# First attention: context, values and weight transposes multiplied by f16 parts instead of f32

### What is the reference?

```python
q = jnp.einsum('bpm,hmd->bphd', x, Q_w) + Q_b
k = jnp.einsum('bpm,hmd->bphd', x, K_w) + K_b
v = jnp.einsum('bpm,hmd->bphd', x, V_w) + V_b
logits = jnp.einsum('bqhd,bkhd->bhqk', q, k) / math.sqrt(D_HEAD)
logits = jnp.where(causal, NEG_MASK, logits)
scores = jax.nn.softmax(logits, axis=-1)
attn = jnp.einsum('bhqk,bkhd->bqhd', scores, v)
return jnp.einsum('bqhd,hdm->bqm', attn, O_w) + O_b
...
h = jax.nn.silu(_tlin(x, w1_w, w1_s)) * _tlin(x, w2_w, w2_s)
h = jax.nn.gelu(_tlin(h, h1_w, h1_s), approximate=False)
h = jax.nn.gelu(_tlin(h, h2_w, h2_s), approximate=False)
return _tlin(h, w3_w, w3_s)
```

### What was edited?

Three groups of f32 operations on TensorE become sums of f16 products, high by high, high by low and low by high, accumulated in PSUM. The output product of a unit (one 128x512 f32 matmul) becomes three f16 matmuls; for that ScalarE casts `ctxn` to its high part six turns behind the sum, VectorE subtracts the low part seven turns behind it, and the product stands nine turns behind it. The last unit keeps its f32 product. The values of pairs 1 to 7 (four f32 matmuls per group) become twelve f16 matmuls per group. The weight transposes (four in f32) become eight in f16 of parts that ScalarE and GpSimd split beforehand, and one ScalarE copy empties both parts. GpSimd splits `wv` and `wo` once at the start. `ctxn` has one buffer instead of two, and `masked` is written in bf16.

```diff
@@ -72,6 +72,8 @@
         x_part = x_sb[:, :, :].rearrange("p (g t) d -> p g (t d)", g=4).bitcast(F16).rearrange("p g (a n) -> p g a n", a=2)
         wv = sb("wv", [P, H0, D0])
         wo = sb("wo", [P, NPAIR, P])
+        wv_part = [sb(f"wv_{part}", [P, H0 - 2, D0], F16) for part in ("hi", "lo")]
+        wo_part = [sb(f"wo_{part}", [P, NPAIR, P], F16) for part in ("hi", "lo")]
         bq = sb("bq", [P, NPAIR])
         bk = sb("bk", [P, NPAIR])
         bv = sb("bv", [P, NPAIR])
...
@@ -89,14 +91,16 @@
         acc = sb("acc", [P, 2, 2, QC])
         rden = sb("rden", [P, P])
         pv_raw = sb("pv_raw", [P, 2, QC])
-        ctxn = sb("ctxn", [P, 2, QC])
+        ctxn = sb("ctxn", [P, QC])
+        ctxn_part = sb("ctxn_part", [P, 2, 2, QC], F16)
         ones2 = sb("ones2", [P, 2, 32])
         rbc = sb("rbc", [P, 2, QC])
         raw = {n: sb(f"raw_{n}", [P, o, i * P]) for n, o, i in LAYERS}
         later = sb("later", [P, QC])
-        masked = sb("masked", [P, 2, QC])
+        masked = sb("masked", [P, 2, QC], BF16)
         squares = sb("squares", [P, NH, P], BF16)
-        w_stage_t = sb("w_stage_t", [P, QC])
+        raw_part = sb("raw_part", [P, 2, QC], F16)
+        ident16 = sb("ident16", [P, P], F16)
         expo = sb("expo", [P, 2, 3])
         most = sb("most", [P, 4])
         ahead = sb("ahead", [P, 2 * P])
...
@@ -171,11 +178,17 @@
         BLOCKS = [(u, t, c) for u in range(NU) for t in range(4) for c in range(u % NQ + 1)]
         BEND = [sum(4 * (w % NQ + 1) for w in range(u + 1)) for u in range(NU)]
 
-        def weight_group(g, part):
+        turned = ps_y[:, :].bitcast(F16).rearrange("p (a n) -> p a n", a=2)
+
+        def weight_rows(g):
+            name, o = FGROUPS[g]
+            return raw[name][:, :, :].rearrange("p o n -> p (o n)") if o is None else raw[name][:, o, :]
+
+        def weight_group(g):
             name, o = FGROUPS[g]
             if o is None:
-                return wt_part[name][:, part, 0, :], ps_y[:, :]
-            return wt_part[name][:, part, :, o * P:(o + 1) * P], ps_y[:, :].rearrange("p (i q) -> p i q", q=P)
+                return wt_part[name][:, :, 0, :], turned
+            return wt_part[name][:, :, :, o * P:(o + 1) * P], turned.rearrange("p a (i q) -> p a i q", q=P)
 
         def width(b):
             u, t, c = BLOCKS[b]
...
@@ -218,10 +231,14 @@
                     ys.append((*waiting.pop(0), count))
                     count += 1
                     if ys[-1][0] == "wt":
-                        SPLIT[turn + 2] = ys[-1][1]
+                        HIGH[turn - 4] = ys[-1][1]
+                        SPLIT[turn - 3] = ys[-1][1]
+                        NORMED.append(turn + 2)
                     if ys[-1][0] == "sum":
                         SCALED[turn + 4] = ys[-1][1]
-                        due.setdefault(turn + 5, []).insert(0, ("yo", ys[-1][1]))
+                        CAST[turn + 6] = ys[-1][1]
+                        LOW[turn + 7] = ys[-1][1]
+                        due.setdefault(turn + 9, []).insert(0, ("yo", ys[-1][1]))
                 turns.append((xs, ys))
             after = []
             for item in waiting + [op for t in sorted(due) if t >= len(TURNS) for op in due[t]]:
...
@@ -232,7 +249,8 @@
                     count += 1
             return before, turns, after
 
-        SCALED, SPLIT = {}, {}
+        SCALED, SPLIT, NORMED, HIGH = {}, {}, [], {}
+        CAST, LOW = {}, {}
         BEFORE, PLAN, AFTER = plan()
         AT = {op[:2]: op[2] for op in BEFORE + [op for _, ys in PLAN for op in ys] + AFTER}
 
...
@@ -314,6 +332,7 @@
                                base=0, pattern=[[-1, P]], channel_multiplier=1).then_inc(s_cst, 1)
             for h in range(2):
                 pool.memset(ones2[:, h, 16 * h:16 * h + 16], 1.0).then_inc(s_cst, 1)
+            pool.tensor_copy(ident16[:, :], ident[:, :]).then_inc(s_id, 1)
 
             for g in range(4):
                 pool.wait_ge(s_xtc[g], 1)
...
@@ -328,33 +347,42 @@
                 pool.tensor_copy(hi_w, w_stage[n]).then_inc(s_hw, 1)
                 pool.wait_ge(s_hw, i + 1)
                 pool.tensor_tensor(lo_w, w_stage[n], hi_w, ALU.subtract).then_inc(s_ws, 1)
-
-            def weight_low(g):
-                pool.wait_ge(s_yf, AT["wt", g] + 1)
-                w_hi, w_lo = weight_group(g, 0)[0], weight_group(g, 1)[0]
-                full = w_stage_t[:, :] if FGROUPS[g][1] is None else w_stage_t[:, :].rearrange("p (i q) -> p i q", q=P)
-                pool.tensor_tensor(w_lo, full, w_hi, ALU.subtract).then_inc(s_fl, 1)
-                if g + 1 == len(FGROUPS):
-                    pool.wait_ge(s_sq, len(FGROUPS) - 1)
-                    pool.tensor_tensor(norms[:, 0:NH, :], norms[:, 0:NH, :], sc_wide[:, :, :], ALU.mult).then_inc(s_nr, 1)
-                    pool.wait_ge(s_nr, 1)
-                    pool.tensor_tensor(norms[:, 0:NH, :], norms[:, 0:NH, :], sc_wide[:, :, :], ALU.mult).then_inc(s_nr, 1)
-                    pool.wait_ge(s_nr, 2)
-                    pool.tensor_tensor(norms[:, 4:6, :], norms[:, 2:4, :], norms[:, 2:4, :], ALU.mult).then_inc(s_nr, 1)
-                    pool.tensor_tensor(norms[:, 0, :], norms[:, 0, :], norms[:, 1, :], ALU.mult).then_inc(s_nr, 1)
+            pool.wait_ge(s_ldw["v"], 16)
+            pool.tensor_copy(wv_part[0][:, :, :], wv[:, 2:, :]).then_inc(s_hw, 1)
+            pool.wait_ge(s_hw, 3)
+            pool.tensor_tensor(wv_part[1][:, :, :], wv[:, 2:, :], wv_part[0][:, :, :], ALU.subtract).then_inc(s_ws, 1)
+            pool.wait_ge(s_ldw["o"], 48)
+            pool.tensor_copy(wo_part[0][:, :, :], wo[:, :, :]).then_inc(s_hw, 1)
+            pool.wait_ge(s_hw, 4)
+            pool.tensor_tensor(wo_part[1][:, :, :], wo[:, :, :], wo_part[0][:, :, :], ALU.subtract).then_inc(s_ws, 1)
+
+            def weight_split(g):
+                pool.wait_ge(s_fh, g + 1)
+                pool.tensor_tensor(raw_part[:, 1, :], weight_rows(g), raw_part[:, 0, :], ALU.subtract).then_inc(s_fl, 1)
+
+            def weight_norms():
+                pool.wait_ge(s_sq, len(FGROUPS) - 1)
+                pool.tensor_tensor(norms[:, 0:NH, :], norms[:, 0:NH, :], sc_wide[:, :, :], ALU.mult).then_inc(s_nr, 1)
+                pool.wait_ge(s_nr, 1)
+                pool.tensor_tensor(norms[:, 0:NH, :], norms[:, 0:NH, :], sc_wide[:, :, :], ALU.mult).then_inc(s_nr, 1)
+                pool.wait_ge(s_nr, 2)
+                pool.tensor_tensor(norms[:, 4:6, :], norms[:, 2:4, :], norms[:, 2:4, :], ALU.mult).then_inc(s_nr, 1)
+                pool.tensor_tensor(norms[:, 0, :], norms[:, 0, :], norms[:, 1, :], ALU.mult).then_inc(s_nr, 1)
 
             def scale(u):
                 pool.wait_ge(s_oc, u + 1)
                 pool.wait_ge(s_rb[u % 2], 64 * (u // 2 + 1))
-                if u >= 2:
-                    pool.wait_ge(s_yp, AT["yo", u - 2] + 1)
-                pool.tensor_tensor(ctxn[:, u % 2, :], pv_raw[:, u % 2, :], rbc[:, u % 2, :], ALU.mult).then_inc(s_cx, 1)
+                if u >= 1:
+                    pool.wait_ge(s_cl, u)
+                pool.tensor_tensor(ctxn[:, :], pv_raw[:, u % 2, :], rbc[:, u % 2, :], ALU.mult).then_inc(s_cx, 1)
 
             for turn, (u, kt) in enumerate(TURNS):
                 if turn in SCALED:
                     scale(SCALED[turn])
                 if turn in SPLIT:
-                    weight_low(SPLIT[turn])
+                    weight_split(SPLIT[turn])
+                if turn == NORMED[-1]:
+                    weight_norms()
                 if kt == 0:
                     continue
                 pool.wait_ge(s_ex, turn + 1)
...
@@ -427,6 +455,19 @@
                 if u >= 2:
                     act.wait_ge(s_cx, u - 1)
                 act.activation(pv_raw[:, u % 2], ps_o[:, :], ACT.Copy).then_inc(s_oc, 1)
+
+            def context_high(u):
+                act.wait_ge(s_cx, u + 1)
+                if u >= 2:
+                    act.wait_ge(s_yp, AT["yo", u - 2] + 1)
+                act.activation(ctxn_part[:, u % 2, 0, :], ctxn[:, :], ACT.Copy).then_inc(s_ch, 1)
+
+            def weight_high(g):
+                if g == 0:
+                    act.wait_ge(s_ldf, 160)
+                else:
+                    act.wait_ge(s_yp, AT["wt", g - 1] + 1)
+                act.activation(raw_part[:, 0, :], weight_rows(g), ACT.Copy).then_inc(s_fh, 1)
 
             def row_norms(name, o):
                 if name == "w3":
...
@@ -457,12 +498,8 @@
                     act.activation(v[:, p % 2, 4 * g:4 * g + 4, :].rearrange("p t d -> p (t d)"), ps_y[:, :], ACT.Copy)\
                         .then_inc(s_yf, 1)
                 elif kind == "wt":
-                    w_hi, w_full = weight_group(i, 0)
                     act.wait_ge(s_yp, n + 1)
-                    act.activation(w_hi, w_full, ACT.Copy).then_inc(s_fh, 1)
-                    if i:
-                        act.wait_ge(s_fl, i)
-                    act.activation(w_stage_t[:, :], ps_y[:, :], ACT.Copy).then_inc(s_yf, 1)
```

(54 more changed lines are left out.)

### What does the profiler show before the change?

One profiled execution on the slowest core, in us unless ns is written; L12 is line 12 of the kernel. 1 busy time (PEld: TensorE's weight loads), 2 busy tenths in 40 slices (PEclk: granted clock), 3 DMA queues, 4 the chain that ended last, 5 costly groups with the idle time before them and its releaser, 6 DMA issues.

```text
span 1761.1 us, 28293 instructions
## 1 busy us (share of the span) xinstructions
PE 1612.2 (92%) x10680; PEld 476.7 (27%) x10680; DVE 1313.5 (75%) x2618; ACT 987.9 (56%) x1173; POOL 718.7 (41%) x460
## 2 busy tenths in 40 slices
PE   7899999999999999995999499999999999999995
PEld 3232323333332323221444211111111111111122
DVE  5767666666757666742566599999999999999965
ACT  3444555445454545442555307777777777777774
POOL 3577887888787888886233100000000000000012
PEclk8999999999999999997999658999999999999998
DMA  5100000000000000000012520111111211111000
GB/s 114 34 11 13 14 12 9 13 13 8 20 7 14 14 14 13 14 13 17 18 37 59 155 43 10 30 28 30 40 24 24 42 24 24 25 24 24 1 2 24
DMA packets 76217, 46.42 MB, mean 26 GB/s; under 512 B 22158, under 2 KB 74930, under 8 KB 76082
## 3 DMA queue, kind: packets, MB, share of 16 engines
q1 hardware_dynamic: 74738, 43.38, 11.5%
q10 hardware_dynamic: 1344, 1.25, 0.2%
HBM read 25.66 MB, written 9.31 MB: 20 GB/s over the span
## 4 chain that ended last, share of the span: by engine, by line
PE 26%; DVE 18%; ACT 4%; DMA 2%; issue 2%; SPq 1%; POOL 0%; DVEq 0%; ACTq 0%; POOLq 0%
DVE maxpart L1908 16%; PE ps_o L1804 10%; PE ps_r L1766 6%; ACT probs L1725 3%; PE ps_h L1151 3%; PE ps_e L1794 2%; DMA qrows<-maxrow 2%; PE ps_h L1161 1%; PE ps_r L1783 1%; PE ps_g L1246 0%; SPq L1647 0%; DVE prod L1391 0%; PE ps_r L1849 0%; PE ps_u L1172 0%; PE ps_j L1197 0%
## 5 line engine op out<-in xcount | busy, mean ns | idle before, releaser
L1908 DVE TENSOR_REDUCE maxpart<-ps_r 128x1 f32<-128x512 f32 x1024 | 634.5, 682 | 25.6 <-PE ps_r L1766 24.0
L1725 ACT ACTIVATE probs<-ps_e 128x1024 f32<-128x1024 f32 x512 | 504.9, 1023 | 194.3 <-PE ps_e L1794 189.3
L369 POOL TENSOR_TENSOR acc<-acc,probs 128x1024 f32<-128x1024 f32 (+3 forms) x256 | 503.4, 1966 | 76.6 <-ACT probs L422 55.1
L422 ACT ACTIVATE probs<-ps_e 128x1024 f32<-128x1024 f32 (+1 forms) x320 | 285.9, 902 | 369.6 <-PE ps_e L591 123.7
L1766 PE MATMUL ps_r<-krows,qrows 60*128 60x512 bf16 x1024 | 347.1, 402 | 50.0 <-DVE maxpart L1908 17.9
L608 PE MATMUL ps_o<-probs,v 128*64 128x512 f32 (+3 forms) x1280 | 307.7, 560 | 0.2 <-ACT pv_raw L429 0.2
L1690 POOL TENSOR_TENSOR rstd<-veps,power 128x4 f32<-128x4 f32 x8 | 8.1, 1013 | 699.8 <-DVE veps L1958 699.8
L698 DVE TENSOR_REDUCE maxpart<-ps_x 128x2 f32<-128x1024 f32 x192 | 234.5, 1221 | 74.7 <-PE ps_x L516 74.7
L1794 PE MATMUL ps_e<-qrows,krows 62*128 62x512 bf16 x1024 | 279.0, 386 | 3.0 <-DMA qrows<-maxrow 1.3
L1804 PE MATMUL ps_o<-probs,v 128*9 128x512 f32 x2048 | 269.5, 599 | 12.4 <-ACT probs L1725 12.3
L1766 PEld LDWEIGHTS ps_r<-krows,qrows 60*128 60x128 bf16 x1024 | 79.9, 94 | 466.5 <-DVE maxpart L1908 348.3
(11 more groups left out here) (309 smaller groups left out, 1391.7 us busy)
## 6 DMA issues: line engine op xcount, KB each, us to landing
qrows<-q_rows SPq DMA_DIRECT2D x64, 192.0 KB
rbc<-rden SPq DMA_DIRECT2D x128, 64.0 KB, 2.1
q_rows<-parts_q SPq DMA_DIRECT2D x24, 128.0 KB, 2.4
k_rows<-parts_k SPq DMA_DIRECT2D x24, 128.0 KB, 2.4
krows<-k_rows SPq DMA_DIRECT2D x16, 192.0 KB, 5.0
w_rows<-parts_w SPq DMA_DIRECT2D x6, 256.0 KB, 2.3
qrows<-a_rows SPq DMA_DIRECT2D x64, 24.0 KB
qrows<-w_rows SPq DMA_DIRECT2D x64, 24.0 KB
```

What stands on the lines that cost most here:

```text
L369: pool.tensor_tensor(acc[:, u % 2, :, o:], acc[:, u % 2, :, o:], probs[:, turn % RING, :, o:], ALU.add)\
L422: act.activation(probs[:, turn % RING, :, o:], ps_e[:, turn % 2, :, o:], ACT.Exp, scale=1.0 / math.sqrt(D0))\
L1725: act.activation(probs[:, HG * (turn % 2) + hh], ps_e[:, e % 2], ACT.Exp).then_inc(s_ex, 1)
L1908: dve.reduce_max(maxpart[:, at:at + 1], ps_r[:, k, :], AX.X).then_inc(s_bf[k], 1)
```

### What were the times without the change?

| | before |
|---|---|
| median of 3 runs | 1764.58 us (1761.78 to 1764.82) |
| the profiled execution's own time | 1762.89 us |
| its span in the trace | 1761.1 us |
| TensorE busy | 1612.2 us (92%) |
| VectorE busy | 1313.5 us (75%) |
| ScalarE busy | 987.9 us (56%) |
| GpSimd busy | 718.7 us (41%) |

### Did it help?

About level: a run takes 0.18% less time than it did.

| | before | after |
|---|---|---|
| median | 1762.65 us (1761.21 to 1764.82, 17 runs) | 1759.43 us (1757.58 to 1761.16, 17 runs) |
| ratio | 1 | 0.9982, 95% interval 0.9974 to 0.9989 |
| profiled span | 1761.1 us | 1755.9 us |

The kernel became 3.2 us faster, 0.18%, where 19.5 us were forecast.

What follows compares the result with a forecast made beforehand. TensorE was taken to bound the kernel in the first attention; 12.0 us from the values and 12.4 us from the output products make 24.4 us, less a fifth about 19.5 us, so 1745 us, range 1738 to 1757 us.

Steps and rivals of the forecast that it cites:

- off the path: 31 contexts: a ScalarE cast and a VectorE subtraction each, beside the path, on engines with a third or more time free.
- The terms of the saving: TensorE: 0.43 us on each of 28 value groups, 0.40 us on each of 31 output products, 24.4 us in all.
- if weight loads stayed hidden: Values on TensorE: condition for a group's twelve f16 matmuls to cost three 512-column passes, 0.66 us instead of 1.09 us.
- The deduction: A fifth off the 24.4 us, leaving about 19.5 us, because GpSimd runs about as slowly as TensorE in the longest units.
- the ring of six buffers: Between GpSimd and TensorE: the buffers through which a faster TensorE was to meet GpSimd's pace; part of the fifth deducted.
- The strongest way to the other side: ScalarE, waiting for the context, delays exponentials, then VectorE's maxima: 1.2 us on each of 31 units, 37 us lost, 1778 us.
- the chance given to a slower kernel: Whole kernel: 0.07 for slower, beside 0.86 for faster by over 0.2% and 0.07 for within 0.2%.

### Why was the prediction wrong?

- **The main cause: the added subtraction on VectorE, which was called off the path.** The prediction put it on an engine with a third of its time free, beside TensorE's path. Without it the changed kernel took 1749.7 us, 12.5 us less than before instead of 3.2 us: it gives back 9.3 us. Put alone into the kernel before, with nothing waiting for it, it cost 13.8 us (1775.9 us), 7.7 us of it in the six middle pairs of heads. VectorE's free third is an average over 100 us. In the first half of each pair of heads, where the projections stand, VectorE is busier (71% against 60% in pair 3 before), and the subtraction put alone into the kernel before lost 1.2 us there in each middle pair and nothing in most second halves. There TensorE waits for VectorE to free the one buffer of the maxima products: 10.9 us over six pairs before, 24.9 us after, and 21.6 us without the subtraction, so the earlier arrival of TensorE has its part in them (said below). With the maxima shortened on VectorE, and TensorE's work unchanged, the changed kernel took 1733.4 us.

- **Why 0.68 us of work cost so much: it waited for GpSimd.** The subtraction reads both inputs from SBUF, the on-chip memory beside PSUM, where GpSimd's running sums lie too. It took 0.68 us where GpSimd was idle or just at the end of a sum, and up to 2.78 us where a sum had begun (24 of 31 started within a sum, and each ended 0.55 or 0.56 us after it), 48.3 us in all instead of 21 us. Replaced by an operation of the same length, place and waits that reads one input, each took 0.68 us, and the kernel took 1750.4 us, 11.1 us less than before. So by the medians 7.9 us (11.1 - 3.2) of the 9.3 us are the wait for GpSimd. The other 1.4 us needn't be the operation's own time: over the six middle pairs, at full granted clock, the kernel with the one-input operation and the one with none took the same 574.2 us, and pair 0, in which they differ by 1.2 us, ran at a mean granted clock of 0.89 in the one and 0.92 in the other. The Trainium skill, "SBUF — State Buffer", section "Who interferes with whom", says that a VectorE instruction with two inputs in SBUF contends with a GpSimd instruction that reads it, while one with a single input, outside VectorE's two-port modes, does not. The traces of both kernels agree with that, at 1.56 us on average with two inputs and 0.68 us with one.

- **The terms of the saving were mis-sized.** A group of values was to fall from 1.09 to 0.66 us if weight loads stayed hidden; it fell to 0.78 us, 65 ns for each of twelve 128-column matmuls instead of 55. The output product was to fall from 1.06 to 0.66 us and fell to 0.75 us. So the values save 8.7 us instead of 12.0 us, the products 9.6 us instead of 12.4 us, and with 0.4 us from the weight transposes TensorE saves 18.7 us, not 24.4 us. From there to the 3.2 us measured, 9.3 us go to the subtraction and 6.2 us to what is said next.

- **The values' saving arrived, the output product's mostly not.** With the values alone in f16 the kernel took 1753.5 us, 8.6 us less, all that the timeline shows: the waits ahead of the maxima products stay at 10.9 us over six pairs. Without the subtraction the whole change gives 12.5 of 18.7 us, so the rest gave about 4 of 10 us, and over the six middle pairs only 0.4 of 7.9 us (7.9 us with the whole change less its subtraction, 7.5 us with the values alone). The waits ahead of the maxima products then still are 21.6 us over these pairs: TensorE arrives sooner and waits for VectorE. With the maxima shortened, the changed kernel with its subtraction gained 14.1 us over the six pairs, where TensorE has 15.3 us less to do; some of that may come from waits that the kernel before had too. The later place of the product has a part in it: moved alone, with the product in f32, it cost 1.8 us over these pairs and got them back outside them. How the missing 6.2 us divide between the two was not isolated.

- **The deduction was given to the wrong mechanism.** A fifth was taken off because GpSimd would hold TensorE up through the ring of six buffers. GpSimd did not become the limit: its idle time ahead of the wide sums grew from 37.6 to 49.5 us, and TensorE's matmuls waited 1.0 us in all for the exponentials that the ring could hold up. It did harm on another way, by holding up VectorE. So 3.2 us instead of 19.5 us isn't a larger deduction of that kind.

- **The strongest way to the other side** was that ScalarE, waiting in order for the context, and VectorE behind it, hold up exponentials and maxima. ScalarE's cast waited for the context once, 0.5 us, and VectorE for the cast once, 11.8 us among the turns of the last unit, which has no maxima products beside it. The later place of the output product alone didn't change the time of the kernel (ratio 0.9997). What held the maxima up was the subtraction's own length. With the values put back into f32 in the changed kernel, the context path and the weight transposes alone lost 13.8 us. So the chance given to a slower kernel had a ground, but by another way; the values' saving hid it.

### What carries over to other kernels?

An engine's free share says nothing about the turns in which it is waited for: before adding an operation to it, look at who waits for it at that place. In these kernels a VectorE operation with two inputs in SBUF, placed beside GpSimd work that reads SBUF, has to be priced at nearly its own time plus what is left of GpSimd's instruction (0.55 us behind its end, for an operation of 0.68 us); those with one input there kept their length (0.67 to 0.69 us for the stand-in, 0.75 us for `q_lo`). The cheap test is to put the added operation alone into the old kernel, with nothing that waits for it.

### What did the runs show of the hardware?

- A wait for GpSimd shows in the trace as a longer VectorE instruction, not as idle time: 0.68 us became 2.19 us at one place, and VectorE's busy time from 40 to 800 us rose from 490.34 to 534.73 us. GpSimd pays too: the two sums beside it took 5.11 us instead of 4.85 us. The same section of the Trainium skill's "SBUF — State Buffer" states, of VectorE's two-port modes, that whichever issues first gets the shared pair of ports for its whole instruction and the other is fully blocked. The subtraction has two inputs and runs in no such mode by that section, and the trace shows the like of it when GpSimd was first: started 0.71 us into a sum, it ended 0.55 us after that sum's end, 0.13 us less than its own 0.68 us, and one started 0.13 us before a sum's end was not longer.
- At full granted clock twelve 128-column f16 matmuls, each with a weight load of its own, went at 65 ns each, where three 512-column passes of an output product took 0.25 us each, its step to the next operation included.
